# Attention over a regrouped table of keys and values, with one product moved to GpSimd

## What was changed

After the last layer norm, keys and values are computed and kept in `big` (AC and NA), and no longer stored as a table. A tenth pass over the edges, `kv`, has the rows half alone: the node rows are 256 wide instead of 128, are cut into three bf16 terms in ten pieces of 1280 columns (VectorE two subtractions, ScalarE one copy a piece), a group has 12 matrix products of 256 columns, ScalarE takes 128x1024 values a group out of PSUM into a ring of four, and 512 KB a group are stored as units of 4 KB. The attention gathers the units of a group with one indirect transfer of 128 descriptors of 4 KB, into a ring of eight, issued six groups ahead. The product with the edge terms is done by GpSimd; VectorE does the product with q one group ahead, and the one-hots of q are made three groups ahead instead of two. In the first pass, loads of the row of node numbers are issued for the set two ahead, at the last group of a set, instead of for the next set at its first group; the metadata come in 2 pieces instead of 8, and the first cut of the node rows is made in the metadata stage.

```diff
@@ -57,7 +57,7 @@
 SURE = E // GSLOTS
 GCOLS = -(-GROUPS // P)
 HB = 8
-PIECES = 8
+PIECES = 2
 PGROUPS = GROUPS // PIECES
 ATRIPS = GROUPS // RING
 SETS = GROUPS // RING
@@ -161,9 +161,10 @@
     do("add", NA, RE)
     do("layer_norm", NA, D, None, None, False, XT, None, False)
 
+    do("linear_nat", [(XT, "kv", 0)], 2 * D, None, AC, None)
+    do("attn_prep")
+    do("edges", "kv", 0)
     do("linear_nat", [(XT, "q", 0)], D, None, RE, None)
-    do("linear_nat", [(XT, "kv", 0)], 2 * D, None, AC, "kv")
-    do("attn_prep")
     do("attn")
     do("attend")
     do("norm_out", RE, HT, ACT.Identity, False)
...
@@ -417,7 +419,7 @@
         upper = big[:, :].bitcast(BF16).rearrange("p (n t) -> p n t", t=2)[:, :, 1]
         REST, LOW = HT * NODES_PAD - EARLY, AC * NODES_PAD - EARLY
         hots_t = onehot[:, :, :].bitcast(BF16)[:, :, 0:GSLOTS]
-        kv_r = part_of_big([P, RING, PER, 2 * D], NA * NODES_PAD)
+        kv_r = part_of_big([P, Q, PER, 2 * D], HT * NODES_PAD + BKT * SUMS_W)
         eh_r = part_of_big([P, RING, PER, D])
         node_f = weights[:, 0:GROUPS * UNIT]
         oht_r = weights[:, GROUPS * UNIT:GROUPS * UNIT + 2 * GSLOTS].rearrange("p (r k e) -> p r k e", r=2, k=PER)
...
@@ -642,6 +669,7 @@
                     store_row(0, 0)
                     store_row(0, 1)
                     load_row(0, 0)
+                    load_row(0, 1)
                     for c in range(DROWS):
                         w_ = min(P, GROUPS * UNIT - c * P)
                         sp.wait_ge(nodes_kept, c + 1)
@@ -657,10 +685,11 @@
                             if n["edges"] == 0 and q % RING == 0:
                                 if not (last and k >= 2):
                                     store_row(i + (k + 2) // SETS_LAP, (k + 2) % SETS_LAP)
-                                if not (last and k >= 3):
-                                    load_row(i + (k + 1) // SETS_LAP, (k + 1) % SETS_LAP)
+                            if n["edges"] == 0 and q % RING == RING - 1 and not (last and k >= 2):
+                                load_row(i + (k + 2) // SETS_LAP, (k + 2) % SETS_LAP)
                             sp.wait_ge(evicted, base + g + 1)
-                            sp.dma_start(units_of(way, g), unit_ring[:, q, :, :]).then_inc(stored[q], 16)
+                            sp.dma_start(units_of(way, g), kv_ring[:, q % RING, :, :] if way == "kv" else unit_ring[:, q, :, :])\
+                              .then_inc(stored[q], 16)
                 laps(sp, TRIPS // 2, lap)
                 if n["edges"] == 0:
                     for k in range(2):
@@ -756,6 +785,8 @@
                 w = own[way][2]
                 base, laps_before = n["edges"] * GROUPS, n["edges"] * TRIPS
                 units = rec_units if way == "attr" else msg_units
+                if way == "kv":
+                    return
                 if n["edges"] == 0:
                     for s in range(SETS):
                         if s >= RING:
@@ -776,15 +807,24 @@
                         bass.IndirectOffsetOnAxis(ap=unit_at[w][:, g:g + 1], axis=0)).then_inc(gathered[q], 16)
 
             def attn(n):
+                for q in range(Q):
+                    pool.wait_ge(stored[q], 16 * TRIPS * len(PASSES))
+
+                def gather(g):
+                    if g >= Q:
+                        pool.wait_ge(attn_ready, g - Q + 1)
+                    pool.indirect_dma_start(
+                        kv_r[:, g % Q, :, :].rearrange("p k w -> p (k w)"), None, kv_units,
+                        bass.IndirectOffsetOnAxis(ap=unit_at["d"][:, g:g + 1], axis=0)).then_inc(kv_in[g % Q], 16)
+
+                for g in range(AHEAD):
+                    gather(g)
                 for g in range(GROUPS):
-                    q = g % RING
-                    if g >= RING:
-                        pool.wait_ge(attn_ready, g - RING + 1)
-                    for k in range(PER):
-                        pool.indirect_dma_start(
-                            kv_r[:, q, k, :], None, table["kv"],
-                            bass.IndirectOffsetOnAxis(ap=src_at[:, g * PER + k:g * PER + k + 1], axis=0))\
-                            .then_inc(kv_in[q], 16)
+                    pool.wait_ge(kq_made, g + 1)
+                    pool.wait_ge(eh_in[g % RING], 16 * (g // RING + 1))
+                    pool.tensor_tensor(kq(g), kq(g), eh_r[:, g % RING, :, :], ALU.mult).then_inc(scores_made, 1)
+                    if g + AHEAD < GROUPS:
+                        gather(g + AHEAD)
 
             walk(pool, setup=setup, scatter=scatter, edges=edges, attn=attn)
 
@@ -897,14 +937,26 @@
                         pe.wait_ge(row_hot, base + g + 1)
                         if not (first and q < RING):
                             pe.wait_ge(evicted, base + g - RING + 1)
-                        for j in range(UNIT):
+                        for j in range(UNIT if way == "kv" else 0):
+                            for t, piece in enumerate((upper[0:NT, ds(at_[q] * 2 + AC * NODES_PAD, 2 * D)],
+                                                       kv_mid[0:NT, ds(at_[q] * 2, 2 * D)],
+                                                       kv_low[0:NT, ds(at_[q] * 2, 2 * D)])):
+                                ins = pe.matmul(ps[:, 2 * r + j // 2, j % 2 * 2 * D:(j % 2 + 1) * 2 * D],
+                                                hots_t[0:NT, r, j * P:(j + 1) * P], piece, start=t == 0, stop=t == 2)
+                        for j in range(0 if way == "kv" else UNIT):
                             c = slice(j * P, (j + 1) * P)
                             for b in (NA * NODES_PAD, REST, LOW):
                                 ins = pe.matmul(ps[:, r, c], hots_t[0:NT, r, c], upper[0:NT, ds(at_[q] + b, D)],
                                                 start=b == NA * NODES_PAD, stop=b == LOW)
                         ins.then_inc(rows_mm, 1)
-                pe.wait_ge(low_cut, FIFTHS * (n["edges"] + 1))
+                if way == "kv":
+                    pe.wait_ge(low_cut, FIFTHS * KV_PASS + KV_CUTS)
+                    pe.wait_ge(mid_cut, KV_CUTS)
+                else:
+                    pe.wait_ge(low_cut, FIFTHS * (n["edges"] + 1))
                 laps(pe, TRIPS, rows_of)
+                if way == "kv":
+                    return
 
                 def sums(i, first, last):
                     for q in range(Q):
...
@@ -1153,10 +1205,20 @@
                             if n["edges"] == 0 and q % RING == 0 and not (last and k >= 2):
                                 keep_words(i + (k + 2) // SETS_LAP, (k + 2) % SETS_LAP, False)
                             act.wait_ge(rows_mm, base + i * (2 * Q) + h * Q + q + 1)
-                            if not (first and h == 0):
-                                act.wait_ge(stored[q], 16 * (laps_before + i * 2 + h))
-                            act.activation(unit_ring[:, q, :, :], ps[:, q % RING, :].rearrange("p (k f) -> p k f", f=D),
-                                           ACT.Copy).then_inc(evicted, 1)
+                            if way == "kv":
+                                if q >= RING:
+                                    act.wait_ge(stored[q - RING], 16 * (laps_before + i * 2 + h + 1))
+                                elif not (first and h == 0):
+                                    act.wait_ge(stored[q + RING], 16 * (laps_before + i * 2 + h))
+                                r = q % RING
+                                act.activation(kv_ring[:, r, :, :].rearrange("p j w -> p (j w)"),
+                                               ps[:, 2 * r:2 * r + 2, :].rearrange("p a b -> p (a b)"),
+                                               ACT.Copy).then_inc(evicted, 1)
+                            else:
+                                if not (first and h == 0):
+                                    act.wait_ge(stored[q], 16 * (laps_before + i * 2 + h))
+                                act.activation(unit_ring[:, q, :, :], ps[:, q % RING, :].rearrange("p (k f) -> p k f", f=D),
+                                               ACT.Copy).then_inc(evicted, 1)
 
                             if n["edges"] and q % RING == 0 and not last:
                                 act.wait_ge(row_hot, base + i * (2 * Q) + h * Q + q + RING)
@@ -1178,6 +1240,11 @@
                             act.wait_ge(rows_out[c % 2], 16 * (c // 2))
                         act.activation(node_rows[0:w_, c % 2, :], ps[0:w_, 6 + c % 2, 0:P], ACT.Copy)\
                            .then_inc(nodes_kept, 1)
+                if way == "kv":
+                    for k in range(KV_CUTS):
+                        act.wait_ge(rest_made, FIFTHS * KV_PASS + k + 1)
+                        act.activation(kv_mid[0:NT, kv_piece(k)], upper_gath[0:NT, kv_rest(k)], ACT.Copy)\
+                           .then_inc(mid_cut, 1)
                 laps(act, TRIPS // 2, keep_rows)
                 if n["edges"] == 0:
                     for k in range(2):
...
@@ -1562,6 +1619,10 @@
```

(98 more changed lines are left out.)

40 lines of the change are left out of this document (28 added, 12 removed).

## What the kernel has to compute

```python
Q = (x @ WQ).reshape(N, H, dh)
K = (x @ WK).reshape(N, H, dh)
V = (x @ WV).reshape(N, H, dh)
Eh = (edge_attr @ WE).reshape(-1, H, dh)
score = K[src] * Q[dst] / jnp.sqrt(jnp.float32(dh)) * Eh
score = jnp.exp(jnp.clip(score.sum(-1, keepdims=True), -5.0, 5.0))
msg = V[src] * score
wV = jax.ops.segment_sum(msg, dst, num_segments=N)
Z = jax.ops.segment_sum(score, dst, num_segments=N)
h_attn = (wV / (Z + ATTN_EPS)).reshape(N, D)
```

## Where the time went without the edit

| | |
|---|---|
| time, median of 3 runs (lowest, highest) | 11267.74 us (11263.18, 11270.58) |
| the profiled execution: time, span | 11233.09 us, 11231.4 us |
| granted TensorE clock, mean of the span | 0.802 |
| busy: TensorE, VectorE, GpSimd, ScalarE | 68%, 63%, 42%, 32% |
| indirect transfers that GpSimd issues in the attention | 1088, 987 ns each |
| indirect transfers that it issues for the gathers of sum and msg passes | 2176, 989 ns each |

### Profiler output for the unedited kernel

How to read it: one execution, slowest core, us unless ns; L and a number is a source line. 1 busy time by engine, 2 the same in 40 slices (tenths; PEclk the granted TensorE clock), 3 DMA queues, 4 the chain that set the end, 5 groups by cost and what they waited for, 6 DMA issues and landing times.

```text
span 11231.4 us, 236927 instructions
## 1 busy us (share of the span) xinstructions
PE 7654.4 (68%) x62215; PEld 6618.8 (59%) x62216; DVE 7126.5 (63%) x17124; ACT 3598.1 (32%) x7653; POOL 4759.5 (42%) x4704
## 2 busy tenths in 40 slices
PE   4689893667776877773898777777777765444444
PEld 3466662566765766762677766767667654444443
DVE  7566662345756656556565688787787875544545
ACT  0122221310602404204601635535446342333333
POOL 0676763555053161350053063261450635656563
PEclk7555556788888998996999998999999987666665
DMA  8666665365674864850797796896886955444456
GB/s 330 179 192 189 194 189 95 138 230 148 238 243 124 323 183 169 290 151 12 224 389 295 267 327 230 306 332 220 314 298 244 323 198 138 130 126 130 126 130 81
DMA packets 1645820, 2370.94 MB, mean 211 GB/s; under 512 B 415268, under 2 KB 945031, under 8 KB 1645275
## 3 DMA queue, kind: packets, MB, share of 16 engines
q1 hardware_dynamic: 1191614, 1275.19, 34.7%
q0 software_dynamic: 318912, 1049.03, 28.9%
q10 hardware_dynamic: 135133, 44.86, 1.7%
HBM read 1484.68 MB, written 955.08 MB: 217 GB/s over the span
## 4 chain that ended last, share of the span: by engine, by line
PE 21%; issue 11%; DVE 7%; another core or an unknown queue 7%; ACT 3%; SPq 2%; DMA 1%; DVEq 1%; POOL 0%; ACTq 0%; POOLq 0%
PE ps L903 8%; PE ps L925 7%; PE ps L922 4%; SPq L663 2%; DVE gath L1657 1%; DVE gath L1728 1%; ACT gath L1195 1%; ACT gath L1158 1%; PE ps L943 1%; DVE heads L1732 1%; DVEq L533 0%; DVE gath L1722 0%; PE ps L935 0%; ACT onehot L1205 0%
## 5 line engine op out<-in xcount | busy, mean ns | idle before, releaser
L774 POOL DMA_INDIRECT gath<-msg_units,unit_at_d x2176 | 2151.9, 989 | 3614.8 <-DMA msg_units<-gath 2391.7
L925 PE MATMUL ps<-onehot,gath 128*128 128x125 f32 x17408 | 2506.3, 300 | 976.4 <-issue 393.4
L925 PEld LDWEIGHTS ps<-onehot,gath 128*128 128x128 f32 x17408 | 2260.4, 208 | 1222.3 <-issue 924.4
L903 PE MATMUL ps<-big,onehot 125*128 x29376 | 2029.5, 227 | 428.1 <-ACT gath L1158 215.7
L903 PEld LDWEIGHTS ps<-big,onehot 125*128 125x128 bf16 x29376 | 1877.2, 100 | 582.0 <-issue 528.9
L1158 ACT ACTIVATE gath<-ps 128x512 f32<-128x512 f32 x2448 | 1420.2, 597 | 1056.7 <-PE ps L903 690.1
L1607 DVE TENSOR_SCALAR onehot<-row_b,part 125x512 bf16<-125x512 uint8 x2448 | 1132.4, 482 | 936.0 <-PE ps L903 643.5
L1650 DVE TENSOR_TENSOR onehot<-ps,node_d 128x500 f32<-128x500 f32 x2176 | 1461.2, 672 | 178.7 <-issue 158.8
L784 POOL DMA_INDIRECT big<-kv_table,src_at x1088 | 1073.5, 987 | 896.5 <-DVE gath L1743 429.5
L750 POOL DMA_INDIRECT rec<-big,idx_ring x832 | 963.0, 1157 | 427.6 <-issue 346.6
L1669 DVE TENSOR_TENSOR big<-big,ps 128x125 f32 x2176 | 607.0, 279 | 783.5 <-PE ps L925 723.8
(11 more groups left out here) (255 smaller groups left out, 8804.4 us busy)
## 6 DMA issues: line engine op xcount, KB each, us to landing
msg_units<-gath SPq DMA_DIRECT2D x2176, 256.0 KB
big<-ea_units SPq DMA_DIRECT2D x1088, 256.0 KB
ea_units<-rec SPq DMA_DIRECT2D x16, 4352.0 KB
rec<-gath SPq DMA_DIRECT2D x272, 256.0 KB
big<-rec SPq DMA_DIRECT2D x272, 256.0 KB
big<-in_attr_t SPq DMA_DIRECT2D x208, 256.0 KB
rec<-big SPq DMA_DIRECT2D x1, 43296.0 KB, 152.0
gath<-msg_units,unit_at_d POOLq DMA_INDIRECT x2176
```

Of the source, the lines that this page charges most:

```text
L774: pool.indirect_dma_start(att_slot(q) if way == "attr" else gath[:, q, :], None, units, bass.IndirectOffsetOnAxis(ap=unit_at[w][:, g:g + 1 ...
L903: ins = pe.matmul(ps[:, r, c], hots_t[0:NT, r, c], upper[0:NT, ds(at_[q] + b, D)], start=b == NA * NODES_PAD, stop=b == LOW)
L925: ins = pe.matmul(ps[:, RING + r, 0:NT], unit_ring[:, q, j, :], hots[:, r, j, :], start=j == 0, stop=j == UNIT - 1)
```

## Timing with the edit

Faster: a run takes 5.2% less time than it did.

| | before | after |
|---|---|---|
| time, median of 4 runs (lowest, highest) | 11269.16 us (11263.18, 11277.0) | 10680.8 us (10654.0, 10708.0) |
| ratio, 95% interval | | 0.9478 [0.9453, 0.9502] |
| span of the profiled execution | 11231.4 us | 10681.0 us |
| attention: from GpSimd's first transfer to the last sum on TensorE | 9304.4 to 11137.4: 1833 us | 9644.0 to 10586.1: 942 us |
| from the first product of the linear layers to the attention's first transfer | 9260.8 to 9304.4: 44 us | 9199.7 to 9644.0: 444 us |

The kernel is 588 us faster by the medians. The two profiled executions differ by 550 us, since that of before was a low one. The parts add up to it within 4 us: 891 us less in the attention, 400 us more ahead of it, 56 us less in the first pass, and a first pass that begins 7 us earlier.

A forecast was written before the change was run, and what follows sets the result against it. The prediction took GpSimd's queue to bound the attention. From 11268 us, minus 825 (attention), plus 435 and 45 (tenth rows half), minus 10 (table's store), minus 45 (first pass) gave 10868, stated as 10880 us, range 10750 to 11060 us.

The forecast's parts named there:

- Most of the rest is waiting for VectorE to release one of four buffers, while VectorE waits for data.: Attention before: of 6.64 us a group, transfers and issue make 5.2 us; most of the rest is GpSimd's wait for buffers.
- With TensorE near 3 us and imperfect overlap I take 3.6 us a group.: Attention after the change: 3.6 us a group, 980 us in all, 825 us saved.
- GpSimd's product at twice VectorE's time, 1.4 us.: Attention: VectorE needs 0.69 us for the product, GpSimd an estimated twice that; GpSimd's transfer and product take 2.7 us a group.
- VectorE falls to 2.8 us: Attention: with the product moved to GpSimd, VectorE's work falls from 3.3 to about 2.8 us a group.
- Columns, bytes and evicted values a group all double, so ... 1.6 us a group, 435 us.: Tenth rows half: from 0.86 us a group today to between 1.4 and 1.7 us, taken as 1.6 us, adding 435 us.
- cut, start and drain: Tenth rows half: 20 unhidden subtractions of 1.48 us for the cut, with start and drain, add 45 us.
- the table's store: Storing keys and values as a table goes away, minus 10 us.
- The first pass, 45 us.: First pass: loads no longer queue behind a store, 40 us saved; the early cut adds 5 us to the saving.
- the lead stays three groups: First pass: reason for counting only 40 us of VectorE's 156 us one-hot wait for row loads as saved.
- The way to a slower kernel: Attention at 5.5 us a group, 1495 us, and rows half at 2.2 us, 600 us: 11400 us; chance of slower 0.04.

## Review

### Why the prediction was wrong

The main cause of the 588 us: the attention fell from 1833 to 942 us because a group is fetched by one indirect transfer of GpSimd instead of four. With four transfers a group in the new kernel (product on VectorE) it took 11547.0 us, with one 10678.7 us; the attention alone took 1815 and 954 us. In the trace with four, TensorE's signals reach the waiting engines up to 14 us late while GpSimd issues transfers back to back; with one they are on time. The price, computing and storing key and value for every edge slot, is 400 us, and the first pass gave 56 us.

Forecast were 10880 us with a range of 10750 to 11060 us; it took 10680.8 us. The direction was right. What failed are the two largest terms, the attention (3.6 us a group, measured 3.42) and the tenth rows half (1.6 us a group, measured 1.36), both sized too long, and the explanation of the wait in the attention before.

- **"Most of the rest is waiting for VectorE to release one of four buffers, while VectorE waits for data."** Wrong as a mechanism. GpSimd did wait for the buffers, but VectorE did not wait for data: with a ring of eight the same four transfers took the same 6.6 us a group, with the data landed 19.6 us or more before the product that reads them. VectorE waited for TensorE's signal that the rows of q were ready. While GpSimd issued some 16 transfers in a row, for 20 us, that signal came up to 14 us after TensorE's product had ended, and VectorE mostly went on 2 to 3 us after GpSimd had stopped because its ring was full. GpSimd's 5 us a group and part of VectorE's work so came one after the other, whatever the depth of the ring. With one transfer a group the signals are on time (within 0.02 us) and VectorE has no gap over 4 us. The profile's label "remote" (586 of 710 us, while "DMA" had 35 us) was the hint: a wait that something other than a recorded landing or a product just over had ended. In the kernel before, all 57 such waits of VectorE between 9400 and 11000 us end at one of TensorE's signals. Why the signals are late is open.

- **"With TensorE near 3 us and imperfect overlap I take 3.6 us a group."** It was 3.42 us, and the attention was 891 us shorter instead of 825. TensorE's 3.0 us a group were carried over from a stage where its granted clock was 0.68; in the fuller stage the clock was 0.94 and it was busy 2.44 us a group (357.5 us for 146.5 groups). That left VectorE, 94% busy, as the limit. The 3.6 us were TensorE's 3.0 us and an allowance for imperfect overlap; VectorE alone, busy 3.2 us a group, accounts for nearly all of the 3.42.

- **GpSimd's product at twice VectorE's time, 1.4 us.** It took 1.30 us. The estimate of the Trainium skill's "GPSIMD Engine Reference", section 3.1, would be lower: its 4497 ns for 2048 values scaled to 512 values are an estimate of 1.1 us. The step after it, that VectorE falls to 2.8 us, missed: it was busy 3.2 us a group (471.2 us for 146.5 groups). Its clamp stretched from 0.18 to 0.79 us, and with the product back on VectorE the kernel took 10678.7 us, the same. The clamp, and with the clamp left out the product with the scores (0.68 to 1.42 us), lasts until GpSimd's product is over or, with its own work left to do, a little longer; the product with a PSUM operand (0.68 us) is not held. The Trainium skill's "SBUF — State Buffer", section "SBUF: two separate sides", has this as an exclusive lock on the port pair that VectorE and GpSimd share: "whichever of {DVE op in a 2-port perf mode, or with two SBUF inputs (only against a GpSimd op that reads SBUF); GpSimd op} starts first gets the pair for the whole instruction". The traces agree for the two products; which mode the clamp runs in no trace tells, but it is held too. By that rule the loss was there to be read: one operation of VectorE behind the product pays nearly what is taken off.

- **"Columns, bytes and evicted values a group all double, so ... 1.6 us a group, 435 us."** It was 1.36 us and 373 us. Doubling the time of a group was the error. With 12 products of 128 columns a group TensorE was busy 63 ns a product (44.05 us for 698) and idle for 12% of the time; with 12 of 256 columns it was busy 112 ns (49.30 us for 442), 1.77 times and not twice, and idle for 1.4%. A group went from 0.86 to 1.36 us, 1.58 times. The DMA engines carry 386 GB/s at a share of 0.96, so both are near their limit at once. With cut, start and drain and without the table's store 470 us were forecast, 400 us measured.

- **The first pass, 45 us.** 56 us, of two opposite parts: with the row loads put back alone the kernel took 10770.9 us, so their place gives 90 us, and by elimination the rest of the change (metadata in two pieces, the early cut) takes back 35 to 50 us. The forecast counted only 40 us for the loads, since "the lead stays three groups". The lead did stay, and VectorE's wait for the rows still fell from 196 to 136 us; that a load no longer stands behind a store is the likely reason, not tested apart.

- **The way to a slower kernel** (the product stretched until a group takes 5.5 us) did not happen: what was stretched was VectorE's clamp, by 0.61 us. Its sum was wrong as well: 1495 us for the attention and 600 us for the rows half, in place of 980 and 435, add up to 11548 us and not 11400.

The misses of 66, 70 and 11 us all point the same way. They are 147 of the 200 us. Rounding the sum up from 10868 to 10880 us is 12 more, and the profiled execution of before, from which the stages are read, lies 36 us below the median that the forecast starts from. No run shows why three separate terms missed to the same side; it may be chance.

### What to carry to other kernels

Count the indirect transfers, not their bytes: here each cost GpSimd 1.2 to 1.4 us whether it carried 128 KB or 512 KB, and a long row of them held up the signals that other engines wait for. Where idle time is put down to "remote" and the data's landing lies far ahead of the reader, a deeper ring did not help here and fewer transfers did; look when the other signals that the reader waits for arrive. Pauses between the transfers are a second way to try; no run here did. And before work moves from VectorE to GpSimd, look which instruction of VectorE comes next: one with two SBUF operands, or a clamp as here, waits the move out.

### What the runs showed of the hardware

- While GpSimd issues indirect transfers back to back, TensorE's semaphore signals reach the waiting engines late: up to 13.5 us after the product's end in the kernel before and 14.2 us in the new kernel with four transfers a group, and in bursts once GpSimd pauses. With one transfer a group they come within 0.02 us. VectorE's and ScalarE's signals are on time in all three. TensorE's ends are modelled in the profile, but it had begun later products. The cause is open.
- With TensorE and ScalarE idle, VectorE is slowed beside such transfers though it shares no data with them: a loop turn of three products takes 6.8 us against 2.38 us, with register and branch instructions of 0.63 us against 0.044 us in the mean; written out with waits on constants a turn takes 4.2 us against 2.2, with VectorE's own signals 0.7 or 1.5 us late. The transfers themselves lose nothing (1495 against 1494 us for 1088). By the rule of "SBUF: two separate sides" in the Trainium skill's "SBUF — State Buffer", only operations of VectorE with two SBUF inputs or in a two-port mode contend with GpSimd; the trace differs, since a loop of products with one operand in SBUF and one in PSUM stands just as long (6.7 us a turn). The cause is open.
- GpSimd's issue of a transfer of 128 pieces of 1 KB goes from 1.23 to 1.39 us after some 200 us of back-to-back transfers, with the DMA engines at a third of their time. Beside VectorE's written-out products it was at 1.33 us (75 in 100 us) from the start.
- One indirect transfer of 128 pieces of 4 KB every 1.29 us filled the DMA engines: 409 GB/s at a share of 1.03.
